# First attention: query products over 64 rows, and the values of two units made back to back at every second step

## The chip, the core and the metric

The kernel runs on one core of a Trainium2 chip. The metric is the device time of one execution in microseconds (us), the median of three runs. The core has four compute engines that work at the same time, each through its own instructions in order: TensorE (PE in the rows; its weight loads, which run beside the matmuls, are PEld), VectorE (DVE), ScalarE (ACT) and GpSimd (POOL). SyncE (SP) issues DMAs. Engines wait for each other through semaphores, counters that an instruction raises when it is done.

## What is computed

The program is two layers of cross attention and expert networks on `x` of 32 blocks of 64 x 256. The change lies in the first attention alone:

```python
x = x + _L0_xattn_ref(_layernorm(x, axis=-1), ctx_2048, W_q, W_kv, W_out, b_out)

xs, cs = swapaxes(x, 1, 2), swapaxes(context, 1, 2)   # (32, 256, 64)
q, (k, v) = xs @ W_q, split(cs @ W_kv, 2)             # 8 heads of 64
attn = softmax(einsum('bhqd,bhkd->bhqk', q * scale, k))
out = einsum('bhqk,bhkd->bhqd', attn, v)
return swapaxes(out.reshape(b, n, 512) @ W_out + b_out, 1, 2)
```

Each of the 32 blocks has 256 queries, 256 keys, 8 heads and a model width of 64. The first expert network, the second attention and the second expert network follow; the change does not touch them.

## The kernel before

**Tiles and units.** `x_all` holds the blocks in 16 tiles; a tile is two blocks, block b in rows 64b to 64b+63. W_q and W_k are multiplied together ahead of the loop (`score_w`), and W_v with W_out (`out_w`), so a head needs one product of 64 rows on the query side, the scores against the raw context, the values from the raw context, and a last product for the output. A **unit** is one block (b = unit % 2) and one pair of heads; a tile has 8 units, the phase 128.

**What one unit needs**, in order, with the line that the profile gives:

- PE project (L406): queries into `ps_q`, 2 matmuls of 128 x 256. The normalised rows are split in a high and a low float32r part. For block b, `x_split` holds the high part in that block's 64 rows and the low part in the other 64, and `score_w` has the weights twice, so the first matmul over 128 rows adds high and low at once, and the second adds the weights' low part.
- ACT keep_q_high (L520, CAST) and DVE part_q (L568): `q_split`, high and low.
- PE score (L431): 12 matmuls into `ps_s`, 64 rows each, in pairs: one half of the array for each of the two heads. `ps_s` has two buffers.
- DVE maxima (L575), ACT exponents (L527, four ACTIVATEs, each with a read of its sum), DVE denominators (L594, RECIPROCAL), POOL normalise (L364, 128 x 1024).
- PE turn_probs (L448): 16 transposes of 64 x 64 into `ps_pT`, which has one buffer; ACT copies one half of it out (L536) and DVE the other (L582), into `probs_T` (in the rows: `o_w`, whose room it borrows), two buffers.
- PE values (L462): 4 matmul instructions (8 records) with 64 columns of weights into `ps_o`; the result is copied to `heads` by ACT for odd units (L542) and by DVE for even ones (L588).

After a tile's last unit, PE output (L477) makes 8 matmul instructions (16 records) into the second half of `ps_q`; DVE update (L601) adds them to `x_all`. Once a tile PE also transposes the context (L416), copied by ACT (L514).

**Order.** Every engine runs a hand-written `step(i, j)`, one step for each unit, and the steps of different units are staggered. In step j each engine does, in this order:

- PE: score(j), with its last two matmuls held until the probabilities of j-4 are normalised and both copies of unit j-5 are out of `ps_pT`; turn_probs(j-4); project(j+3); values(j-5). In a step that has an output, project(j+3) comes behind it.
- ACT: keep_q_high(j+2); exponents(j-1); copy_turned(j-4); for odd j copy_heads(j-5).
- DVE: part_q(j+2); maxima(j); denominators(j-1); copy_turned(j-4); for even j copy_heads(j-5).
- POOL: normalise(j), and at fixed steps of a tile the splitting of the next tile's context and rows (part_context, centre_rows, scale_rows, part_rows).

Score(j) also waits until exponents(j-2) are done, since both use the same buffer of `ps_s`. The rows on PE name each instruction's rows and columns of the array: 128\*128 for project, 64\*128 for score and turn_probs, 128\*64 for values and output.

Of the kernel before, what the change touches and what calls it, by code (L numbers as in the profile page):

```python
# [13 lines left out]
P = 128  # L14
# [235 lines left out]
def first_attention(nc, ctx_in, ctx_tile, ctx_twice, ctx_loaded, x_all, stats, mean_var, rstd, ident, score_w, out_w, bias0, room, prefetch, zero_picked):  # L250
    with ExitStack() as ctx:
# [21 lines left out]
        ps_o = s.ps("ps_o", [P, D])  # L273
# [32 lines left out]

        with nc.Block() as block:
# [14 lines left out]
            def _(pool):  # L322
# [11 lines left out]
                def centre_rows(i, j):  # L334
                    t = tile_of(i, j)
                    wait(pool, x_parted, 2 * (t - 1))
# [10 lines left out]
                def part_rows(i, j, b):  # L347
                    t, k = tile_of(i, j), j // UNITS % 2
                    own, other = slice(b * S, (b + 1) * S), slice((1 - b) * S, (2 - b) * S)
                    pool.wait_ge(xn_ready, t + 1)  # L350
                    wait(pool, q_done, UNITS * (t - 1))
                    nc.gpsimd.tensor_tensor(x_split[own, k, b, :], xn[own, k, :], one[own].to_broadcast([S, D]),
                                            ALU.mult).then_inc(x_high, 1)
                    pool.wait_ge(x_high, 2 * t + b + 1)

                    nc.gpsimd.tensor_tensor(x_split[other, k, b, :], xn[own, k, :], x_split[own, k, b, :],  # L356
                                            ALU.subtract).then_inc(x_parted, 1)
                    pool.wait_ge(x_parted, 2 * t + b + 1)
# [8 lines left out]
                def step(i, j):  # L367
# [22 lines left out]
                for b in range(2):  # L390
                    part_rows(0, 0, b)
# [2115 lines left out]
```

## Time and profile before

| | us |
|---|---|
| median of three runs (1278.04 to 1278.32) | 1278.06 |
| the profiled execution | 1278.64 |
| its span, first to last instruction | 1276.8 |
| PE busy, of the span | 1164.9 (91%) |
| DVE busy | 889.2 (70%) |
| ACT busy | 828.1 (65%) |
| POOL busy | 755.1 (59%) |

The first attention runs from about 20 us to 449 us of the span. PE's matmul records overlap: a matmul is shown until its result has landed, while the next has started. So the time that a group takes on PE is read from its start to the start of the next group, not from its duration. The same holds in small for ACT and DVE, where an instruction can start about 0.1 us before the record of the one ahead of it ends. Steps of 2.8 to 3.1 us repeat through the phase; a tile of 8 steps with its output is some 25.5 us.

### The profile page before, as it was taken

The numbers are of one execution on the slowest core, as the hardware profiler recorded it, in microseconds if no ns is written. First come the engines' busy times: TensorE is split into PE (matmuls) and PEld (weight loads), VectorE is DVE, ScalarE is ACT, GpSimd is POOL, SyncE is SP. The second block draws the span as 40 slices with busy tenths as digits, with TensorE's granted clock in tenths as the row PEclk, the third lists the DMA queues.
The fourth block names the chain that finished last, engine by engine and source line by source line (L and its number), as shares of the span: only waits on it lengthen the run. The fifth ranks groups of instructions, "written<-read, shape, count | busy, mean of one in ns | idle before, by whom it ended". The sixth has DMA issues, their size and how long they took to land. (4 is left out here: it accounts for less than half of the span.)

```text
span 1276.8 us, 32051 instructions
## 1 busy us (share of the span) xinstructions
PE 1164.9 (91%) x9974; PEld 973.6 (76%) x9974; DVE 889.2 (70%) x1998; ACT 828.1 (65%) x2794; POOL 755.1 (59%) x674
## 2 busy tenths in 40 slices
PE   2999999999999979998679999999999999849993
PEld 1677777777777678777568999899898999849893
DVE  3777778777778654347577778778787778745554
ACT  0888889888888743343466766666666666615552
POOL 2788888888888533005166667576767667441036
PEclk9999999999999959999799999999999999969997
DMA  7941221122111061112000000000000001403356
GB/s 224 306 125 52 78 70 49 49 74 74 49 49 51 2 227 68 58 54 69 8 5 5 10 5 22 6 22 4 21 4 21 8 13 57 114 29 109 109 160 193
DMA packets 76179, 84.66 MB, mean 66 GB/s; under 512 B 7126, under 2 KB 71613, under 8 KB 75830
## 3 DMA queue, kind: packets, MB, share of 16 engines
q1 hardware_dynamic: 71478, 70.98, 17.6%
q0 software_dynamic: 4608, 12.52, 3.2%
q8 instruction: 49, 0.80, 0.3%
q14 instruction: 44, 0.36, 0.1%
HBM read 46.06 MB, written 37.49 MB: 65 GB/s over the span
## 5 line engine op out<-in xcount | busy, mean ns | idle before, releaser
L364 POOL TENSOR_TENSOR probs<-probs,rden 128x1024 f32<-128x1024 f32 x128 | 242.4, 1894 | 67.1 <-DVE rden L594 60.4
L527 ACT ACTIVATE probs<-ps_s,neg_max 128x256 f32<-128x256 f32 x512 | 240.9, 514 | 0.4 <-DVE neg_max L575 0.3
L1722 PE MATMUL a_ps_p<-second_parts,a_rowsT_high 128*128 128x512 f32 x512 | 174.9, 423 | 3.6 <-DVE a_sin L1963 2.2
L1658 POOL TENSOR_TENSOR a_cos<-a_cos,a_sin 128x512 f32<-128x512 f32 x96 | 125.9, 1312 | 69.4 <-DVE a_sin L1963 68.5
L1872 ACT ACTIVATE a_probs<-a_ps_s,a_neg_max 128x128 f32<-128x128 f32 x256 | 90.7, 366 | 107.9 <-DVE a_neg_max L1970 107.9
L575 DVE TENSOR_REDUCE neg_max<-ps_s 128x4 f32<-128x1024 f32 x128 | 155.7, 1216 | 4.4 <-PE ps_s L431 4.3
L431 PEld LDWEIGHTS ps_s<-ctx_split,q_split 64*128 64x128 f32 x1536 | 105.5, 189 | 50.1 <-issue 45.6
L462 PE MATMUL ps_o<-o_w,ctx_T 128*64 128x256 f32 x1024 | 138.8, 392 | 0.6 <-ACT heads L542 0.6
L431 PE MATMUL ps_s<-ctx_split,q_split 64*128 64x256 f32 x1536 | 134.7, 305 | 2.6 <-ACT probs L527 2.6
L527 ACT ACTIVATION_READ_ACCUMULATOR probs<-ps_s,neg_max 128x1 f32 x512 | 125.4, 245 | 0.0
L1668 POOL TENSOR_TENSOR a_probs<-a_probs,a_rden 128x512 f32<-128x512 f32 x64 | 66.7, 1043 | 94.9 <-DVE a_rden L1976 94.7
L1661 POOL TENSOR_TENSOR a_cos<-a_cos,a_inv_rms 128x512 f32<-128x512 f32 x96 | 101.6, 1058 | 7.5
L1722 PEld LDWEIGHTS a_ps_p<-second_parts,a_rowsT_high 128*128 128x128 f32 x512 | 89.6, 193 | 17.3 <-issue 3.0
L1722 PE MATMUL a_ps_p<-second_parts,a_rowsT_low 128*128 128x512 f32 x256 | 101.8, 398 | 0.0
L462 PEld LDWEIGHTS ps_o<-o_w,ctx_T 128*64 128x64 f32 x1024 | 62.3, 136 | 35.0 <-ACT o_w L536 1.0
L568 DVE TENSOR_TENSOR q_split<-ps_q,q_split 128x256 fp32r<-128x256 f32 x128 | 53.6, 419 | 48.9 <-ACT q_split L520 48.8
L582 DVE COPY o_w<-ps_pT 128x512 f32<-128x512 f32 x128 | 86.0, 672 | 1.7 <-PE ps_pT L448 1.7
L448 PE MATMUL ps_pT<-ident,probs 64*128 64x64 f32 x2048 | 85.3, 222 | 1.5 <-DVE o_w L582 1.5
L536 ACT COPY o_w<-ps_pT 128x512 f32<-128x512 f32 x128 | 81.6, 637 | 3.4 <-PE ps_pT L448 3.4
L448 PEld LDWEIGHTS ps_pT<-ident,probs 64*128 64x128 f32 x2048 | 79.9, 138 | 3.1 <-issue 2.7
L406 PE MATMUL ps_q<-x_split,score_w 128*128 128x256 f32 x256 | 65.4, 338 | 13.9 <-POOL x_split L356 6.7
L1953 DVE TENSOR_REDUCE a_mean_sq<-a_square 128x4 f32<-128x512 f32 x96 | 65.4, 682 | 17.6 <-ACT a_square L1843 17.0
(325 smaller groups left out, 3128.6 us busy)
## 6 DMA issues: line engine op xcount, KB each, us to landing
picked_rows<-zero SPq DMA_DIRECT2D x16, 1152.0 KB, 5.0
a_rows<-picked_rows SPq DMA_DIRECT2D x46, 128.0 KB, 2.0
picked_rows<-e_y SPq DMA_DIRECT2D x46, 128.0 KB, 1.7
w<-L_ffn_W SPq DMA_DIRECT2D x4, 1408.0 KB, 11.6
ctx_twice<-ctx SPq DMA_DIRECT2D x32, 128.0 KB, 2.7
x_all<-x SPq DMA_DIRECT2D x4, 512.0 KB, 5.7
ctx_tile<-ctx SPq DMA_DIRECT2D x16, 128.0 KB, 2.1
w<-L_ffn_W SPq DMA_DIRECT2D x2, 1024.0 KB, 15.8
```

Source lines behind the costliest of these rows:

```text
L364: nc.gpsimd.tensor_tensor(p3, p3, rden[:, j % 4, :].unsqueeze(2).to_broadcast([P, 4, D]), ALU.mult).then_inc(probs_ready, 1)
L431: last = nc.tensor.matmul(ps_s[:, j % 2, 2 * r + qb, :], q_split[own, j % 4, qp, qb * P:(qb + 1) * P], ctx_split[own, k, b, cp, :], start= ...
L448: last = nc.tensor.transpose(ps_pT[:, half, 4 * r + 2 * kb + qb, :], probs[own, j % 4, 2 * r + qb, kb * P:(kb + 1) * P], ident[own, own])
L462: last = nc.tensor.matmul(ps_o[r * E0:(r + 1) * E0, :], ctx_T[:, k, kb, b * E0:(b + 1) * E0], probs_T[:, j % 2, r, kb, :], start=(kb == 0) ...
L527: last = nc.scalar.activation(probs[:, j % 4, c, :], ps_s[:, j % 2, c, :], ACT.Exp, bias=neg_max[:, j % 4, c:c + 1], scale=1.0, accum_out= ...
L536: nc.scalar.copy(halves_T[:, j % 2, 0], ps_pT[:, 0]).then_inc(turned_a, 1)
L575: nc.vector.tensor_reduce(neg_max[:, j % 4, :], ps_s[:, j % 2], AX.X, ALU.max, negate=True).then_inc(max_ready, 1)
L582: nc.vector.tensor_copy(halves_T[:, j % 2, 1], ps_pT[:, 1]).then_inc(turned_d, 1)
L1658: nc.gpsimd.tensor_tensor(turned_cos[:, n], turned_cos[:, n], turned_sin[:, n], ALU.add).then_inc(summed_up, 1)
L1661: nc.gpsimd.tensor_tensor(turned_cos[:, n], turned_cos[:, n], inv_rms[:, 2 * (j % 2) + n, :].unsqueeze(2).to_broadcast([P, HG, DH]), ALU.m ...
L1722: last = nc.tensor.matmul(ps_p[n][:], rowsT[r][:, k, source, c, :], weights[w][:, c, :], start=(m == 0), stop=(m == 5))
L1872: last = nc.scalar.activation(probs[:, m, a, :], ps_s[:, a, :], ACT.Exp, bias=neg_max[:, m, a:a + 1], scale=1.0, accum_out=den[:, m, a:a + 1])
```

## The change

Three things are changed.

- **Project** takes 64 rows, those of its own block, of both operands. The low part of the rows now lies in the same rows as the high part, so three matmuls (high x high, low x high, high x low) take the place of two.
- **Values** are made for two units at a time, at every second step, ahead of turn_probs: at even j, values of units j-6 and j-5, 8 matmul instructions into `ps_o`, now two units wide. `heads` is copied for two units at once, 128 x 512, by ACT for every second pair (steps j % 4 == 2) and by DVE for the others (j % 4 == 0).
- **POOL** splits a tile's rows with two instructions of 128 x 256 (`keep_rows_high` in step 2, `part_rows` in step 3) where it had four of 64 x 256.

```diff
-        ps_o = s.ps("ps_o", [P, D])
+        ps_o = s.ps("ps_o", [P, 2, D])
...
-                def part_rows(i, j, b):
+                def keep_rows_high(i, j):
...
+                    nc.gpsimd.tensor_tensor(x_split[:, k, 0, :], xn[:, k, :], one[:].to_broadcast([P, D]), ALU.mult).then_inc(x_high, 1)
+
+                def part_rows(i, j):
+                    t, k = tile_of(i, j), j // UNITS % 2
+                    pool.wait_ge(x_high, t + 1)
+                    nc.gpsimd.tensor_tensor(x_split[:, k, 1, :], xn[:, k, :], x_split[:, k, 0, :], ALU.subtract).then_inc(x_parted, 1)
...
-                    for b in range(2):
-                        if j % UNITS == 2 + b and exists(i, j + UNITS - 2 - b):
-                            pool.wait_ge(probs_ready, BODY0 * i + j + 1)
-                            part_rows(i, j + UNITS - 2 - b, b)
+                    if j % UNITS in (2, 3) and exists(i, j + UNITS - j % UNITS):
+                        pool.wait_ge(probs_ready, BODY0 * i + j + 1)
+                        (keep_rows_high, part_rows)[j % UNITS - 2](i, j + UNITS - j % UNITS)
...
-                    pe.wait_ge(x_parted, 2 * t + b + 1)
+                    pe.wait_ge(x_parted, t + 1)
...
-                    for part in range(2):
-                        last = nc.tensor.matmul(ps_q[:, 0, :], score_w[:, j // 2 % 4, part, :], x_split[:, k, b, :],
-                                                start=(part == 0), stop=(part == 1))
+                    own = slice(b * E0, (b + 1) * E0)
+                    for n, (xp, wp) in enumerate(((0, 0), (1, 0), (0, 1))):
+                        last = nc.tensor.matmul(ps_q[:, 0, :], score_w[own, j // 2 % 4, wp, :], x_split[own, k, xp, :],
+                                                start=(n == 0), stop=(n == 2))
...
                 def values(i, j):
 
-                    g, k, b = BODY0 * i + j, j // UNITS % 2, j % 2
-                    pe.wait_ge(turned_a, g + 1)
-                    pe.wait_ge(turned_d, g + 1)
+                    k, own_pair = j // UNITS % 2, j // 2 % 2
+                    pe.wait_ge(turned_a, BODY0 * i + j + 2)
+                    pe.wait_ge(turned_d, BODY0 * i + j + 2)
                     pe.wait_ge(ctxT_ready, tile_of(i, j) + 1)
...
@@ -484,6 +486,8 @@
...
+                    if j % 2 == 0 and exists(i, j - 6):
+                        values(i, j - 6)
                     if exists(i, j - 4):
                         turn_probs(i, j - 4)
...
-                    if exists(i, j - 5):
-                        values(i, j - 5)
...
@@ -532,14 +534,13 @@
                 def copy_turned(i, j):
                     g = BODY0 * i + j
                     act.wait_ge(turned, g + 1)
-                    wait(act, pv_done, g - 1)
+                    wait(act, pv_done, pair_of(i, j))
...
-                    nc.scalar.copy(heads[j // UNITS % 2][:, b, j // 2 % 4, :], ps_o[:]).then_inc(heads_a, 1)
+                    act.wait_ge(pv_done, pair_of(i, j) + 1)
+                    wait(act, out_done, tile_of(i, j) - 1)
+                    nc.scalar.copy(heads[j // UNITS % 2][:, :, j // 2 % 4, :], ps_o[:]).then_inc(heads_a, 1)
...
-                    if j % 2 == 1 and exists(i, j - 5):
-                        copy_heads(i, j - 5)
+                    if j % 4 == 2 and exists(i, j - 6):
+                        copy_heads(i, j - 6)
...
-                    if j % 2 == 0 and exists(i, j - 5):
-                        copy_heads(i, j - 5)
+                    if j % 4 == 0 and exists(i, j - 6):
+                        copy_heads(i, j - 6)
```

How this moves PE's work shows in its list of instructions. Before, one step of the first tile, from a score to the values behind it (`ps_s` scores, `ps_pT` turned probabilities, `ps_q` queries, `ps_o` values; lines of the kernel before):

```order
L431 MATMUL ps_s<-ctx_split,q_split 128x256 [waits exp_ready,ctx_parted,q_ready]
L431 MATMUL ps_s<-ctx_split,q_split 128x256 x9
L431 MATMUL ps_s<-ctx_split,q_split 128x256 [waits turned_copied_by_dve,turned_copied_by_act,probs_ready]
L431 MATMUL ps_s<-ctx_split,q_split 128x256
L448 MATMUL ps_pT<-ident,probs 128x64 x16
L406 MATMUL ps_q<-x_split,score_w 128x256 [waits q_ready,x_parted]
L406 MATMUL ps_q<-x_split,score_w 128x256
L462 MATMUL ps_o<-o_w,ctx_T 64x256 [waits ctxT_ready,heads_copied_by_dve,turned_copied_by_dve,turned_copied_by_act]
L462 MATMUL ps_o<-o_w,ctx_T 64x256 x3
```

The same place of the changed kernel, an even step and the start of the odd one behind it (lines of the changed kernel):

```order
L432 MATMUL ps_s<-ctx_split,q_split 128x256 [waits exp_ready,ctx_parted,q_ready]
L432 MATMUL ps_s<-ctx_split,q_split 128x256 x9
L432 MATMUL ps_s<-ctx_split,q_split 128x256 [waits turned_copied_by_dve,turned_copied_by_act,probs_ready]
L432 MATMUL ps_s<-ctx_split,q_split 128x256
L464 MATMUL ps_o<-o_w,ctx_T 64x256 [waits ctxT_ready,heads_copied_by_act,turned_copied_by_dve,turned_copied_by_act]
L464 MATMUL ps_o<-o_w,ctx_T 64x256 x7
L449 MATMUL ps_pT<-ident,probs 128x64 x16
L407 MATMUL ps_q<-x_split,score_w 128x256 [waits q_ready,x_parted]
L407 MATMUL ps_q<-x_split,score_w 128x256 x2
L432 MATMUL ps_s<-ctx_split,q_split 128x256 [waits exp_ready,ctx_parted,q_ready]
```

The values of two units now stand between score and turn_probs, in every second step, and the project has three matmuls.

On ACT, before, from the copy of a turned half over the copy of `heads` to the next step (`o_w` is `probs_T`):

```order
L536 COPY o_w<-ps_pT 128x8x64 [waits pv_done,probs_turned]
L542 COPY heads<-ps_o 128x256 [waits pv_done]
L520 CAST q_split<-ps_q 128x256 [waits scores_done,q_done]
L527 ACTIVATE probs,den<-ps_s,neg_max 128x256 [waits probs_turned,max_ready]
L527 ACTIVATE probs,den<-ps_s,neg_max 128x256 x3
L536 COPY o_w<-ps_pT 128x8x64 [waits pv_done,probs_turned]
L520 CAST q_split<-ps_q 128x256 [waits scores_done,q_done]
```

The same place of ACT in the changed kernel:

```order
L538 COPY o_w<-ps_pT 128x8x64 [waits pv_done,probs_turned]
L543 COPY heads<-ps_o 128x2x256 [waits pv_done]
L522 CAST q_split<-ps_q 128x256 [waits scores_done,q_done]
L529 ACTIVATE probs,den<-ps_s,neg_max 128x256 [waits probs_turned,max_ready]
L529 ACTIVATE probs,den<-ps_s,neg_max 128x256 x3
L538 COPY o_w<-ps_pT 128x8x64 [waits pv_done,probs_turned]
```

ACT's order stays: the copy of the turned half, the copy of `heads` where there is one (now in every fourth step, twice as wide), the CAST, and only then the next exponents.

## Rows read from the trace of the kernel before

**Rows 1.** Timeline of PE: start us, us until the last ends, line, operation, count.

```profile
242.77 1.17 PE L431 MATMUL ps_s<-ctx_split,q_split 64*128 64x256 f32 x12
243.75 0.68 PE L448 MATMUL ps_pT<-ident,probs 64*128 64x64 f32 x16
...
244.80 1.08 PE L462 MATMUL ps_o<-o_w,ctx_T 128*64 128x256 f32 x8
245.81 0.98 PE L431 MATMUL ps_s<-ctx_split,q_split 64*128 64x256 f32 x12
246.63 0.65 PE L448 MATMUL ps_pT<-ident,probs 64*128 64x64 f32 x16
247.21 0.50 PE L406 MATMUL ps_q<-x_split,score_w 128*128 128x256 f32 x2
247.64 1.08 PE L462 MATMUL ps_o<-o_w,ctx_T 128*64 128x256 f32 x8
248.66 1.09 PE L431 MATMUL ps_s<-ctx_split,q_split 64*128 64x256 f32 x12
249.56 0.68 PE L448 MATMUL ps_pT<-ident,probs 64*128 64x64 f32 x16
...
251.09 1.90 PE L477 MATMUL ps_q<-heads,out_w 128*64 128x256 f32 x16
252.91 0.50 PE L406 MATMUL ps_q<-x_split,score_w 128*128 128x256 f32 x2
```

**Rows 2.** Timeline of ACT in the same steps.

```profile
242.37 0.23 ACT L527 ACTIVATION_READ_ACCUMULATOR probs<-ps_s,neg_max 128x1 f32 x1
242.47 0.62 ACT L536 COPY o_w<-ps_pT 128x512 f32<-128x512 f32 x1
242.93 0.42 ACT L520 CAST q_split<-ps_q 128x256 fp32r<-128x256 f32 x1
243.20 0.54 ACT L527 ACTIVATE probs<-ps_s,neg_max 128x256 f32<-128x256 f32 x1
...
244.91 0.28 ACT L527 ACTIVATION_READ_ACCUMULATOR probs<-ps_s,neg_max 128x1 f32 x1
...
245.93 0.37 ACT L542 COPY heads<-ps_o 128x256 f32<-128x256 f32 x1 [0.26 <-PE ps_o L462]
...
246.46 0.49 ACT L527 ACTIVATE probs<-ps_s,neg_max 128x256 f32<-128x256 f32 x1
```

**Rows 3.** Timeline of DVE: its copy of the turned half, and the next maximum.

```profile
242.73 0.68 DVE L582 COPY o_w<-ps_pT 128x512 f32<-128x512 f32 x1
...
243.99 1.22 DVE L575 TENSOR_REDUCE neg_max<-ps_s 128x4 f32<-128x1024 f32 x1
```

**Rows 4.** Waits of ACT from 100 to 440 us: in total, times, longest.

```profile
ACT o_w L536 <- PE ps_pT L448: 0.8, 1, 0.8
```

**Rows 5.** Timeline of PE: the first tile's output and the one 14 tiles later.

```profile
71.72 1.90 PE L477 MATMUL ps_q<-o_w,out_w 128*64 128x256 f32 x16
...
429.72 1.90 PE L477 MATMUL ps_q<-o_w,out_w 128*64 128x256 f32 x16
```

**Rows 6.** Timeline of PE in the second attention: products without a change of shape.

```profile
763.29 0.28 PE L1779 MATMUL a_ps_y<-o_high,a_heads_high 128*128 128x256 f32 x1
763.41 0.28 PE L1779 MATMUL a_ps_y<-o_high,a_heads_low 128*128 128x256 f32 x1
```

**Rows 7.** Timeline at the phase's end: turned probabilities behind values, on PE and ACT.

```profile
441.36 0.71 PE L448 MATMUL ps_pT<-ident,probs 64*128 64x64 f32 x16
442.00 1.08 PE L462 MATMUL ps_o<-o_w,ctx_T 128*64 128x256 f32 x8
...
442.11 0.59 ACT L536 COPY o_w<-ps_pT 128x512 f32<-128x512 f32 x1 [0.26 <-PE ps_pT L448]
```

**Rows 8.** Timeline at the phase's start: a score of PE that waited for ACT.

```profile
42.97 0.98 PE L431 MATMUL ps_s<-ctx_split,q_split 64*128 64x256 f32 x12 [0.78 <-ACT probs L527]
```

**Rows 9.** Busy time by stretch: PE, PEld, DVE, ACT, POOL, granted clock, DMA share, GB/s.

```profile
200.00:250.00 50.00, 49.23 (x635) 36.12 (x632) 38.90 (x75) 43.76 (x167) 41.84 (x36) 1.00 0.19 63
```

More of the change, by code:

```diff
@@ L305, in tile_of, with pair_of @@
             return 2 * i + j // UNITS
+        def pair_of(i, j):
+            return BODY0 // 2 * i + j // 2
         with nc.Block() as block:
@@ L335, in centre_rows @@
                     t = tile_of(i, j)
-                    wait(pool, x_parted, 2 * (t - 1))
+                    wait(pool, x_parted, t - 1)
                     mean = mean_var[:, t, 0:1] if isinstance(t, int) else mean_var[:, bass.ds(t, 1), 0:1].rearrange("p a o -> p (a o)")
@@ L389, in _ @@
                 pool.wait_ge(ctx_parted, 2)
-                for b in range(2):
-                    part_rows(0, 0, b)
+                keep_rows_high(0, 0)
+                part_rows(0, 0)
                 turn.run(pool, step)
@@ L453, in values @@
                 def values(i, j):
-                    g, k, b = BODY0 * i + j, j // UNITS % 2, j % 2
-                    pe.wait_ge(turned_a, g + 1)
-                    pe.wait_ge(turned_d, g + 1)
+                    k, own_pair = j // UNITS % 2, j // 2 % 2
+                    pe.wait_ge(turned_a, BODY0 * i + j + 2)
+                    pe.wait_ge(turned_d, BODY0 * i + j + 2)
                     pe.wait_ge(ctxT_ready, tile_of(i, j) + 1)
-                    wait(pe, heads_d if b == 0 else heads_a, UNITS * i + (j + b) // 2)
-                    for kb in range(2):
-                        for r in range(2):
-                            last = nc.tensor.matmul(ps_o[r * E0:(r + 1) * E0, :],
-                                                    ctx_T[:, k, kb, b * E0:(b + 1) * E0],
-                                                    probs_T[:, j % 2, r, kb, :], start=(kb == 0), stop=(kb == 1),
-                                                    skip_group_check=True)
+                    wait(pe, heads_a if own_pair else heads_d, BODY0 // 4 * i + (j // 2 + own_pair) // 2)
+                    for b in range(2):
+                        for kb in range(2):
+                            for r in range(2):
+                                last = nc.tensor.matmul(ps_o[r * E0:(r + 1) * E0, b, :],
+                                                        ctx_T[:, k, kb, b * E0:(b + 1) * E0],
+                                                        probs_T[:, b, r, kb, :], start=(kb == 0), stop=(kb == 1),
+                                                        skip_group_check=True)
                     last.then_inc(pv_done, 1)
@@ L470, in output @@
                     t = tile_of(i, j)
-                    pe.wait_ge(heads_a, UNITS // 2 * (t + 1))
-                    pe.wait_ge(heads_d, UNITS // 2 * (t + 1))
+                    pe.wait_ge(heads_a, UNITS // 4 * (t + 1))
+                    pe.wait_ge(heads_d, UNITS // 4 * (t + 1))
                     wait(pe, x_updated, t)
@@ L512, in copy_context @@
                     act.wait_ge(q_done, 1 if isinstance(t, int) and t == 0 else BODY0 * i + j + 3)
-                    wait(act, pv_done, UNITS * (t - 1))
+                    wait(act, pv_done, UNITS // 2 * (t - 1))
                     nc.scalar.copy(ctx_T[:, j // UNITS % 2].rearrange("p k c -> p (k c)"), ps_q[:, 1, :]).then_inc(ctxT_ready, 1)
@@ L580, in copy_turned @@
                     dve.wait_ge(turned, g + 1)
-                    wait(dve, pv_done, g - 1)
+                    wait(dve, pv_done, pair_of(i, j))
                     nc.vector.tensor_copy(halves_T[:, j % 2, 1], ps_pT[:, 1]).then_inc(turned_d, 1)
                 def copy_heads(i, j):
-                    t, b = tile_of(i, j), j % 2
-                    dve.wait_ge(pv_done, BODY0 * i + j + 1)
-                    wait(dve, out_done, t - 1)
-                    nc.vector.tensor_copy(heads[j // UNITS % 2][:, b, j // 2 % 4, :], ps_o[:]).then_inc(heads_d, 1)
+                    dve.wait_ge(pv_done, pair_of(i, j) + 1)
+                    wait(dve, out_done, tile_of(i, j) - 1)
+                    nc.vector.tensor_copy(heads[j // UNITS % 2][:, :, j // 2 % 4, :], ps_o[:]).then_inc(heads_d, 1)
                 def denominators(i, j):
```

10 lines of the change are left out of this document (removed).

## The prediction

> **What bounds the kernel now.** I read three views: the busy time by stretch, to see how full each engine is; the timeline of PE over a few steps, for what a step costs; and the timelines of ACT and DVE beside it, for who waits for whom. In 50 us of the middle PE is busy for 49.23, ACT for 43.76, POOL for 41.84 and DVE for 38.90, at the full clock (1.00, so 2.4 GHz) [rows 9]. PE looks like the only limit. But the starts on PE show two lengths of step. One goes 245.81 score, 246.63 turn, 247.21 project, 247.64 values, 248.66 next score: 0.82 + 0.58 + 0.43 + 1.02 = 2.85 us. The one ahead of it starts at 242.77 and ends at 245.81, 3.04 us, and its turn starts 0.98 behind the score instead of 0.82 [rows 1]. That score was held.
>
> By what, ACT and DVE show. Exponents end at 242.37 + 0.23 = 242.60 [rows 2]; DVE's copy of the turned half, which stands behind the reciprocal of just these sums, runs from 242.73 to 243.41 [rows 3]; the last pair of score matmuls waits for it, and turn_probs starts at 243.75 [rows 1]. So from the end of the exponents to the end of a held score: **1.15 us**. Then a whole cycle, from a held turn to the next one at every second step: turn 243.75 to values 244.80, 1.05; values to ACT's copy of heads at 245.93, 1.13; to the exponents at 246.46, 0.53; exponents, 243.20 to 244.91 + 0.28, 1.99; and 1.15. The sum is 5.85, and the trace has 249.56 - 243.75 = 5.81 [rows 1, 2]. So the kernel stands on two legs: PE needs 2 x 2.85 = 5.70 for two steps, and this cycle 5.8. A change that unloads PE gains nothing unless the cycle gets shorter too.
>
> The yardstick: outputs of the first and of the fifteenth tile start at 71.72 and 429.72 [rows 5], 14 tiles in 358.0, or **25.57 us a tile**.
>
> **The change on PE alone.** A tile's shapes on the array: score and turn 64\*128, project 128\*128, values 128\*64, so three changes of shape in each step. Removed is what they cost. Project's two matmuls take 0.43 [rows 1], where products of the same width without a change of shape start 0.12 apart [rows 6]: 0.24, so 0.19 goes. Score is 12 matmuls, two at a time on the two halves, 6 x 0.12 = 0.72 against 0.82, so 0.10 goes. For the values I need 16 records back to back: the output is the same form in the same number and takes 252.91 - 251.09 = 1.82, and two separate units 2 x 1.02 = 2.04 [rows 1]. The values change shape on the way in as well, which the output does not; I take 1.88. Added is one matmul per project, 0.12, so project is 0.36. The turn behind the values now changes shape; the phase's end has just this, 441.36 to 442.00, 0.64 instead of 0.58 [rows 7].
>
> Odd step: 0.72 + 0.58 + 0.36 = 1.66. Even step: 0.72 + 1.88 + 0.64 + 0.36 = 3.60. Together 5.26 for 5.70: PE alone would gain 0.44 on every pair.
>
> Here a page speaks. The first rows say: project costs 0.19 more than its matmuls. The Trainium skill, "TensorEngine Tiling (Array Packing)", Key Properties, has that changing the tiling mode drains the TensorE. The trace agrees, and by that rule alone this change gains, which is rival A below.
>
> **The change on the cycle.** ACT works in order: exponents(j-1), copy_turned(j-4), copy_heads, CAST(j+3), exponents(j). Now the turn(j-4) of an even step stands behind 1.88 us of values, and ACT's copy waits for it with the exponents of unit j queued behind the copy. Score(j+2) needs exponents(j), and the next values stand behind that score. That closes a cycle over two steps:
>
> - values of two units: 1.88
> - turn until ACT's copy starts, behind values: 442.11 - 441.36 = 0.75 [rows 7]
> - copy to CAST, 242.47 to 242.93: 0.46; CAST to exponents, to 243.20: 0.27 [rows 2]
> - exponents to the last sum: 1.99 [rows 2]
> - from there to the end of the held score, reciprocal and DVE's copy in between: 1.15 [rows 1 to 3]
>
> That is **6.50 us**. At j % 4 == 2 ACT also copies heads between the copy and the CAST, 128 x 512, the size of its other copy, so 0.46 more: **6.96**. Each is over PE's 5.26 and over today's 5.81. The present cycle holds one unit of values, this one two, and they come ahead of the turn; what left it is project, which now runs beside the copy.
>
> Is anything in it earlier than I think? The score may start once the last sum is in, and PE's own example of such a wait is in rows 8. Between the end of DVE's copy at 243.41 and the turn at 243.75 lie 0.34, of which the last pair of matmuls is 0.12 to 0.2; so a signal takes 0.15 to 0.2. The first ten matmuls are then done 0.15 + 5 x 0.12 = 0.75 after the last sum, while DVE's copy ends 0.81 after it [rows 3]: the held end decides, and without it 0.2 would go. CAST needs project(j+3), which ends at 1.88 + 0.64 + 0.24 + 0.28 (a lone matmul's record [rows 6]) = 3.04 in the cycle; ACT reaches CAST at 1.88 + 0.75 + 0.46 = 3.09. It just fits. In the odd step, exponents(j+1) want maxima(j+1): score(j+1) ends near 3.9, DVE's 1.22 of maximum [rows 3] brings 5.2 or 5.4, and ACT gets there at 5.95. POOL has 16% to spare already [rows 9] and gets two instructions fewer per tile. Its x_parted now rises in its step 3 for both blocks, where the first block's rose in step 2; PE asks for it two steps later, behind the output. I put both at nothing; if that cover failed, PE would wait once a tile ahead of a project that ACT's CAST wants.
>
> **The output.** It stands in an odd step, where PE now has time. In that pair: values 1.88, turn 0.64, project 0.36, score 0.72, turn 0.58, output 1.82 + 0.05 for its change of shape, project 0.36, score 0.72 = 7.13 to the next values, where the cycle alone gives 6.50. So the output costs 0.63, not the 1.8 of today. The once-a-tile context transposes (0.2) and ACT's copy of them lie in idle time.
>
> **Sum.** Two pairs at 6.50, two at 6.96, output 0.63: 27.55 a tile, against 25.57: +1.98. There are 14 tiles between the outputs, and eight steps with values ahead of the first: 15 x 1.98 = 29.7. At the start six steps have no values and run as now. At the end turns no longer alternate with one unit of values each (441.36 to 442.00 to the next turn is 0.64 + 1.0), worth about -1. So +29 on the profiled execution's 1278.64 (span 1276.8 and 1.84 around it): 1307.6. The median of before is 0.6 lower, so **1307 us**.
>
> **Rivals.** *A, PE is the bound after all.* Then a tile is 4 x 5.26 + 1.87 + 0.2 = 23.1 and the change gains 2.5 on each of 15.5 tiles: 1240. For it speaks PE's 98% [rows 9]; against it that a cycle worked out in the same manner gives today's 5.81 within 0.04, and that ACT's order is unchanged. It decides at one point: whether ACT's copy behind the turn waits. Today that wait is 0.8 us in all of 340 [rows 4].
>
> *B, the three project matmuls do not overlap their weight loads.* They all sit on the same 64 rows. The nearest rows for and against: project's own 0.43 for two, 0.22 each, and 0.12 each where the shape stays [rows 1, 6]. With 0.22 a project is 0.64. CAST then waits until 3.3 instead of 3.09 in the pairs without ACT's heads (+0.25), and the output pair has two projects in it (+0.56, in place of its own 0.25): +0.8 a tile, 1320. The Trainium skill, "TensorE: Matmul & The Clock Gate", Part 3: Packing small matmuls, has that LDWEIGHTS overlaps with matmuls in flight only when the row group differs. By that rule B would be the forecast. Rows 6 speak against it: 0.12 apart, all on the same 128 rows, with a 128-column load each; so I keep 0.36.
>
> *C, no change.* The two legs give and take: if DVE's held end and ACT's wide copy both turned out to lie beside the cycle (-0.2 and -0.46 on half the pairs), a tile would be 25.8: 1281.
>
> *D, the clock.* PE would be idle for 1.2 to 1.7 of 6.5 to 7 us. If the granted clock fell to 1.2 GHz, PE's 5.26 would double to 10.5 and the phase would take over 200 us more. Against it: in the phase's start PE waited 0.78 ahead of a score, and that took 0.98, as in the middle at the full clock [rows 1, 8].
>
> **How the numbers follow.** Forecast 1307, chance 0.67, with its own range from 1296 (DVE's part not on the way, 0.2 x 4 a tile) to 1318 (0.15 more in each pair for waits between engines that I have rounded off). B 0.15, A 0.12, C 0.04, D 0.02. From 1294 to 1326 leaves A, C, D and some of the edges out, 0.2. Faster by over 0.2% (about what a measurement of this kernel can tell from no change) is A, 0.12, and a little of C; within it 0.03; slower the rest, 0.84.
>
> **What would show it.** In the changed profile: PE busy near 85% from 100 to 440 us, values in groups of 16 lasting 1.9 from start to start, project 0.36 (B: 0.6), the score held by DVE's copy in even steps; ACT's copy of the turned half waiting 1.3 us for the transposes in every even step, some 60 us from 100 to 440; no more wait of ACT for `ps_o`; starts of values 6.5 and 7.0 apart in turn. If ACT does not wait there and values start 5.3 apart, A holds. If the values' 16 records take 2.04, everything shifts by 0.16 a pair, 10 us up. What would break the whole: an order on ACT or PE other than the one written, or PE's idle time under 5%.

## The result

| kernel | median us | runs | ratio to before, 95% interval |
|---|---|---|---|
| before | 1278.19 | 4 | |
| changed | 1344.58 (1342.63 to 1345.16) | 4 | 1.0514, 1.0496 to 1.0532 |

The change makes the kernel 66 us slower. The forecast was slower, by 29 us, with a range up to 1326: the side was right, the size was not. The span of the profiled execution is 1343.1 us, 66.3 more than before. One thing in the text on the kernel before has to be put right: ACT copies `heads` for the even units, in odd steps, and DVE for the odd ones. No number hangs on it.

Busy times and the granted clock of the changed kernel, from its page (the clock row in 40 slices of the span):

```profile
PE 1197.5 (89%) x10102; PEld 1001.4 (75%) x10102; DVE 898.0 (67%) x1966; ACT 827.0 (62%) x2762; POOL 735.2 (55%) x642
...
PEclk9999999999999996899989999999999999979997
```

PE's own busy time even grew, from 1164.9 to 1197.5; part of that is a lower clock, as shown below. The stretch that answers to [rows 9], with the same columns:

```profile
200.00:250.00 50.00, 45.80 (x542) 33.57 (x542) 35.55 (x62) 39.41 (x146) 33.98 (x28) 0.95 0.19 63
```

PE is busy for 45.80 of 50 us instead of 49.23, and the mean granted clock is 0.95 instead of 1.00. Where the time came from, the outputs tell, as in [rows 5]. Timeline of PE, outputs of the first and of the fifteenth tile:

```profile
76.93 1.95 PE L479 MATMUL ps_q<-o_w,out_w 128*64 128x256 f32 x16
...
486.33 1.95 PE L479 MATMUL ps_q<-o_w,out_w 128*64 128x256 f32 x16
```

The 14 tiles between them take 409.4 us, 29.24 each, where they took 25.57: 51.4 of the 66.3 us. Another 5.2 us are lost ahead of the first output, 8.6 from the fifteenth output to the last (17.26 before, 25.85 now), and 1.1 in all that follows the phase.

**The cycle.** Timeline of PE: the values of two units, what stands behind them, and the next two values:

```profile
257.23 1.95 PE L464 MATMUL ps_o<-o_w,ctx_T 128*64 128x256 f32 x16
259.11 0.71 PE L449 MATMUL ps_pT<-ident,probs 64*128 64x64 f32 x16
...
264.38 1.95 PE L464 MATMUL ps_o<-o_w,ctx_T 128*64 128x256 f32 x16
...
269.94 1.19 PE L432 MATMUL ps_s<-ctx_split,q_split 64*128 64x256 f32 x12 [0.52 <-ACT probs L529]
271.05 1.95 PE L464 MATMUL ps_o<-o_w,ctx_T 128*64 128x256 f32 x16
```

The 16 records of the values take 1.88 from start to start, as forecast. Values start 7.15 and 6.67 apart, where 6.96 and 6.50 were forecast, and in these two rounds the score waits for the exponents. A tile has four rounds; in the one with the output nothing is held, and it takes 7.44 and 7.52 in turn where the clock is full. The last sum of ACT ahead of the values at 248.11, and ACT behind those at 257.23:

```profile
246.60 0.24 ACT L529 ACTIVATION_READ_ACCUMULATOR probs<-ps_s,neg_max 128x1 f32 x1
...
248.11 3.34 PE L464 MATMUL ps_o<-o_w,ctx_T 128*64 128x256 f32 x16
...
259.93 0.59 ACT L538 COPY o_w<-ps_pT 128x512 f32<-128x512 f32 x1 [1.09 <-PE ps_pT L449]
260.42 0.59 ACT L543 COPY heads<-ps_o 128x512 f32<-128x512 f32 x1
260.89 0.39 ACT L522 CAST q_split<-ps_q 128x256 fp32r<-128x256 f32 x1
261.16 0.50 ACT L529 ACTIVATE probs<-ps_s,neg_max 128x256 f32<-128x256 f32 x1
...
262.88 0.24 ACT L529 ACTIVATION_READ_ACCUMULATOR probs<-ps_s,neg_max 128x1 f32 x1
```

Link by link: values to ACT's copy, 257.23 to 259.93, 2.70 (forecast 1.88 + 0.75 = 2.63); copy to heads 0.49, to the CAST 0.47, to the exponents 0.27 (0.46, 0.46, 0.27); exponents to the end of the last sum, 261.16 to 262.88 + 0.24, 1.96 (1.99); from there to the values at 264.38, 1.26 (1.15), and in the round ahead, from 246.84 to 248.11, 1.27. The six links add up to the 7.15 measured. ACT's waits from 100 to 460 us, which answer to [rows 4], and PE's:

```profile
ACT o_w L538 <- PE ps_pT L449: 70.0, 49, 3.0
...
PE ps_s L432 <- ACT probs L529: 22.7, 37, 0.9
```

ACT's copy of the turned half waits in every even step, 70.0 us in all, where it was 0.8 in a stretch nearly as long; and then PE waits for ACT's exponents, 37 times in some 12 tiles, so in three rounds of four.

**The clock.** One group of values stands out above: the one at 248.11 lasts 3.34 instead of 1.95. Busy time in single microseconds around it (PE, PEld, DVE, ACT, POOL, clock, DMA share, GB/s):

```profile
246.00:247.00 1.00, 0.15 (x4) 0.04 (x2) 0.72 (x3) 1.00 (x5) 0.00 (x0) 1.00 0.00 0
247.00:248.00 1.00, 1.00 (x12) 0.85 (x12) 1.00 (x3) 1.00 (x5) 0.87 (x1) 1.00 0.00 0
248.00:249.00 1.00, 1.00 (x8) 0.59 (x8) 0.83 (x2) 1.00 (x6) 1.00 (x1) 0.75 0.00 0
249.00:250.00 1.00, 1.00 (x8) 0.54 (x6) 0.62 (x2) 0.43 (x2) 0.84 (x3) 0.50 0.00 0
250.00:251.00 1.00, 1.00 (x8) 0.44 (x4) 0.00 (x0) 0.00 (x0) 1.00 (x1) 0.50 0.00 0
251.00:252.00 1.00, 1.00 (x16) 0.62 (x14) 0.00 (x0) 0.00 (x0) 0.92 (x2) 0.54 0.00 0
252.00:253.00 1.00, 1.00 (x22) 1.00 (x19) 0.57 (x1) 0.58 (x2) 0.47 (x1) 1.00 0.00 0
```

PE sat idle for 0.85 us, worked for over a microsecond, and then the granted clock went to half, 1.2 GHz, for about 3 us. This happens in some tiles and not in others: the 14 intervals between outputs are 28.34 to 28.51 (seven) or 29.95 to 30.13 (seven). So a plain tile is 28.43 on the mean of the former, and a stretch at half clock costs some 1.6 us. In the middle, then, 40 us come from the plain tile (2.86 x 14) and 11.4 us from the clock ((29.24 - 28.43) x 14).

### The profile page after: what moved, and what is told of

The parts are those of the page before. It is cut to its first block and busy times, and to the rows that moved or that the text cites. A ratio compares the mean times of both kernels' runs of the same rounds, so it can differ in the third digit from the quotient of the medians.

```text
span 1343.1 us, 32011 instructions
## 1 busy us (share of the span) xinstructions
PE 1197.5 (89%) x10102; PEld 1001.4 (75%) x10102; DVE 898.0 (67%) x1966; ACT 827.0 (62%) x2762; POOL 735.2 (55%) x642
## 5 line engine op out<-in xcount | busy, mean ns | idle before, releaser
L432 PE MATMUL ps_s<-ctx_split,q_split 64*128 64x256 f32 x1536 | 177.8, 308 | 29.9 <-ACT probs L529 29.3
L432 PEld LDWEIGHTS ps_s<-ctx_split,q_split 64*128 64x128 f32 x1536 | 140.5, 191 | 52.2 <-issue 33.9
L538 ACT COPY o_w<-ps_pT 128x512 f32<-128x512 f32 x128 | 77.3, 604 | 96.7 <-PE ps_pT L449 96.7
L464 PEld LDWEIGHTS ps_o<-o_w,ctx_T 128*64 128x64 f32 x1024 | 74.7, 148 | 46.0 <-issue 13.3
L449 PE MATMUL ps_pT<-ident,probs 64*128 64x64 f32 x2048 | 90.5, 227 | 1.8 <-POOL probs L365 0.9
L407 PE MATMUL ps_q<-x_split,score_w 64*128 64x256 f32 x384 | 80.2, 316 | 12.1 <-POOL x_split L359 7.3
```

Source lines behind the costliest of these rows:

```text
L407: last = nc.tensor.matmul(ps_q[:, 0, :], score_w[own, j // 2 % 4, wp, :], x_split[own, k, xp, :], start=(n == 0), stop=(n == 2))
L432: last = nc.tensor.matmul(ps_s[:, j % 2, 2 * r + qb, :], q_split[own, j % 4, qp, qb * P:(qb + 1) * P], ctx_split[own, k, b, cp, :], start= ...
L449: last = nc.tensor.transpose(ps_pT[:, half, 4 * r + 2 * kb + qb, :], probs[own, j % 4, 2 * r + qb, kb * P:(kb + 1) * P], ident[own, own])
L464: last = nc.tensor.matmul(ps_o[r * E0:(r + 1) * E0, b, :], ctx_T[:, k, kb, b * E0:(b + 1) * E0], probs_T[:, b, r, kb, :], start=(kb == 0), ...
```

## The experiments

Theory T: a cycle runs through the values, the transposes behind them, ACT's copy, its exponents and the held score, and the pairing doubles the values in it. Rival P: PE's own work, the 64-row project or the paired values, is dearer than what it replaces. Rival K: the half-clock stretches are what costs. Runs is the number of measurements behind the median; four of one kernel differ by up to 5 us, so of single ones smaller differences say nothing. The time per tile is that of 14 tiles between outputs, by PE's timeline, as above.

| run | what differs | us | runs | us a tile |
|---|---|---|---|---|
| v1_project_only | before, 64-row project | 1288.44 | 4 | 25.99 |
| v2_pairs_only | changed, old project | 1339.99 | 1 | 28.76 |
| v3_heads_on_dve | changed, heads by DVE | 1324.15 | 1 | 27.70 |
| v4_project_thrice | changed, project x3 in odd steps | 1343.40 | 1 | 29.13 |
| v13_fill_but_output | the same, but once behind an output | 1333.30 | 1 | 28.43 |
| v5_values_last | changed, values behind project | 1367.36 | 1 | 30.83 |
| v7_values_first_four | changed, four units in probs_T | 1339.06 | 1 | 29.08 |
| v6_values_last_four | both | 1316.70 | 1 | 27.71 |
| v9_last_four_heads_later | both, heads a step later | 1293.62 | 4 | 26.28 |
| x6_single_ahead | before, values ahead of the turn | 1292.98 | 4 | 26.23 |
| x7_single_ahead_64 | the same, 64-row project | 1296.66 | 4 | 26.39 |
| x1_before_heads_dve | before, heads by DVE | 1266.97 | 4 | 24.77 |

### Each half alone

v1_project_only is the kernel before with the diff's lines for project and for POOL, and nothing of the values:

```diff
-                    for part in range(2):
-                        last = nc.tensor.matmul(ps_q[:, 0, :], score_w[:, j // 2 % 4, part, :], x_split[:, k, b, :],
...
+                    own = slice(b * E0, (b + 1) * E0)
+                    for n, (xp, wp) in enumerate(((0, 0), (1, 0), (0, 1))):
+                        last = nc.tensor.matmul(ps_q[:, 0, :], score_w[own, j // 2 % 4, wp, :], x_split[own, k, xp, :],
...
```

> The kernel before with the 64-row project and its three matmuls alone; values as before, one unit in each step. Theory T (a cycle through ACT sets the pace: in the kernel before from the values of an odd unit over ACT's copy of heads to the next held score, 5.81 us for two steps): project is 0.07 shorter in that cycle, 5.75 a pair, so 1270 to 1277 us. Theory P (the 64-row project is what costs, because three matmuls on one half of the array go slowly): slower than 1278, by 0.25 us on each of 128 units, 1300 or more.

v2_pairs_only is the other half: the changed kernel with these lines as they were.

> The changed kernel with the old project, two matmuls over 128 rows, and the old splitting on GpSimd. Theory T: project lies beside the cycle (values 1.88, turn until ACT's copy 0.75, copy and CAST 0.73, exponents 1.99, to the end of the held score 1.27), so the time stays within 8 us of 1344. Theory P (64-row project): it falls by 20 us or more.

v2 is at 1339.99 us, and its tiles without a stretch at half clock are 28.35 to 28.56, the changed kernel's 28.34 to 28.51. So the pairing makes nearly all of the loss, as T has it. v1 is slower than before, 1288.44, ratio 1.0072 (1.0049 to 1.0095): T's forecast of a small gain fell, and P has some truth, though less than half of what it named. Timeline of PE in v1, two steps in the middle, and then behind an output:

```profile
245.98 0.66 PE L446 MATMUL ps_pT<-ident,probs 64*128 64x64 f32 x16
246.52 0.61 PE L404 MATMUL ps_q<-x_split,score_w 64*128 64x256 f32 x3
247.06 1.08 PE L460 MATMUL ps_o<-o_w,ctx_T 128*64 128x256 f32 x8
...
248.98 0.68 PE L446 MATMUL ps_pT<-ident,probs 64*128 64x64 f32 x16
249.45 0.60 PE L404 MATMUL ps_q<-x_split,score_w 64*128 64x256 f32 x3
249.98 1.08 PE L460 MATMUL ps_o<-o_w,ctx_T 128*64 128x256 f32 x8
...
258.08 0.39 PE L404 MATMUL ps_q<-x_split,score_w 64*128 64x256 f32 x1
...
260.14 0.62 PE L404 MATMUL ps_q<-x_split,score_w 64*128 64x256 f32 x3 [0.24 <-DVE q_split L566]
...
263.10 0.44 PE L414 MATMUL ps_q<-ident,ctx_tile 128*128 128x128 f32 x2
263.47 0.62 PE L404 MATMUL ps_q<-x_split,score_w 64*128 64x256 f32 x3
```

From turn to values it is 1.08 and 1.00, where the old form has 1.01 and 1.05 [rows 1]. So the three matmuls without a change of shape ahead of them, but with one behind, take what two with a change on either side took: the 0.07 that I counted as won for each project (0.19 off, 0.12 on) does not come.

What a tile loses, it loses in two of its steps, read from values to values. Across the output it is 255.34 to 260.69, 5.35, and in the kernel before 250.17 to 255.28, 5.11. There the next project waits for DVE's part of the queries (0.24), and from project to project it is 2.06 (258.08 to 260.14) for 1.94 (252.91 [rows 1] to 254.85). The step behind takes 3.33 for 3.02. It has the transposes of the context, which are 128\*128: before, project had their shape and stood 0.20 behind them (257.70, 257.89); now it changes the shape there, 0.37 (263.10 to 263.47), and from it to the values it is 0.55 for 0.41. Later steps give back 0.14. That the third matmul is on the chain project, CAST, part_q, next project across the output is argued only.

### The cycle, shortened and lengthened

v3_heads_on_dve: ACT's wide copy leaves the cycle.

```diff
...
-                    if j % 4 == 2 and exists(i, j - 6):
-                        copy_heads(i, j - 6)
...
-                    if j % 4 == 0 and exists(i, j - 6):
+                    if j % 2 == 0 and exists(i, j - 6):
                         copy_heads(i, j - 6)
```

> The changed kernel with VectorE copying heads for every pair, ScalarE for none. Theory T: ScalarE's wide copy is 0.48 us in the cycle of every second pair (7.15 instead of 6.67), so two pairs of a tile shorten by it: 0.96 x 15 = 14 us less, 1325 to 1335, plain tiles near 27.5. Rival (PE's own work sets the pace): no change, or slower by what VectorE's copy delays its maxima.

v5_values_last: the values behind project, `probs_T` as it was, so the copies wait for the values themselves.

```diff
-                    if j % 2 == 0 and exists(i, j - 6):
-                        values(i, j - 6)
                     if exists(i, j - 4):
                         turn_probs(i, j - 4)
...
                         project(i, j + 3)
+                    if j % 2 == 0 and exists(i, j - 6):
+                        values(i, j - 6)
```

> The changed kernel with the values of two units behind project instead of ahead of the turned probabilities, in the same steps; probs_T keeps two units, so ACT's and DVE's copies of the turned halves now wait for these values themselves. Theory T: the values are still in the cycle, now with turn 0.58, project 0.36 and values 1.95 ahead of the copy: 6.9 and 7.4 us a pair, so 1345 to 1370 us. Rival (only the place ahead of the turn costs): under 1300 us.

v3 takes 1324.15 us, just under T's range, and all its tiles are 27.58 to 27.77: 0.7 less than a plain tile of the changed kernel, where 0.96 was forecast. No tile has the extra 1.6 either, so of the 20 us some 10 come from the shorter cycle and the rest from the clock. v5 takes 1367.36, as T has it; its shortest tiles are 29.69, 1.3 longer. An instruction of ACT taken out of the cycle moves the whole, and moving the values without a free buffer only makes it worse. P has no place for either.

### Position and buffers

v7_values_first_four gives `probs_T` a second pair of units, in `q_w`, which is free in this phase.

```diff
+        probs_T = [probs_T, room2[:, 0, :].rearrange("p (u r k n) -> p u r k n", u=2, r=2, k=2)]
...
-                    wait(act, pv_done, pair_of(i, j))
+                    wait(act, pv_done, pair_of(i, j) - 1)
```

> The changed kernel with four units in probs_T instead of two (the second pair in a tile of weights that is free in this phase), order as in the change. Theory T: the copy waits for the transposes, not for a buffer, so nothing changes: 1344 within 5 us. Rival (the double buffer makes the wait): under 1310 us.

v6_values_last_four is v7 with the values moved as in v5.

> The changed kernel with the values behind project and four units in probs_T, so neither the transposes nor their copies wait for values. ScalarE still copies heads in the same step, so at every second pair its queue waits for the values there. Theory T: those pairs keep a cycle like that of the kernel before with two units in it, about 6.8; the others fall to what PE or ScalarE need, 5.4: a tile of 4 pairs near 24.4 and the output 1 to 1.8, so 1278 to 1300 us. Rival P (PE's own work sets the pace): 1340.

v9_last_four_heads_later is v6 with the copies of heads in the step behind.

```diff
-                    if j % 4 == 2 and exists(i, j - 6):
-                        copy_heads(i, j - 6)
+                    if j % 4 == 3 and exists(i, j - 7):
+                        copy_heads(i, j - 7)
...
+                    if j % 4 == 1 and exists(i, j - 7):
+                        copy_heads(i, j - 7)
...
```

> As the kernel with values behind project and four units in probs_T, and the copies of heads one step later (ScalarE at the end of the odd step, VectorE at its start), so that nobody waits for the values of two units. Theory T: no cycle goes through the values any more; PE's 5.3 to 5.5 or ScalarE's 5.33 a pair remain, a tile of 23.3 to 24.8 with its output: 1240 to 1268 us, faster than the kernel before. Rival P (the 64-row project and the paired values are dearer for PE than what they replace): 1278 or more.

v7 changes nothing in a plain tile (28.33 to 28.49), so the buffer alone is not the matter. With both, v6 falls to 27.71 a tile, and with the copies out of the way v9 falls to 26.28, 1293.62 us. In the direction of T, each of the two removes part of the loss, but both ended above T's ranges, and v9 is still slower than before (1.011, 1.0088 to 1.0132). P's forecast for v9, 1278 or more, came in, but its reason does not hold alone, as PE still waits: it is busy for 94.45 us of the 100 from 200 to 300. Why, v9's timelines of ACT and PE show:

```profile
247.19 1.95 PE L465 MATMUL ps_o<-o_w,ctx_T 128*64 128x256 f32 x16
...
249.88 0.66 PE L450 MATMUL ps_pT<-ident,probs 64*128 64x64 f32 x16
...
250.58 0.59 ACT L539 COPY q_w<-ps_pT 128x512 f32<-128x512 f32 x1 [0.86 <-PE ps_pT L450]
...
252.12 0.39 PE L433 MATMUL ps_s<-ctx_split,q_split 64*128 64x256 f32 x2 [0.58 <-DVE q_w L584]
...
253.34 1.95 PE L465 MATMUL ps_o<-q_w,ctx_T 128*64 128x256 f32 x16
```

Now the odd step's score and transposes stand behind the values, and ACT waits for them there (0.86); later PE's held score waits for DVE's copy behind those exponents (0.58). Each waits for the other once in two steps, and this pair takes 6.15 (247.19 to 253.34), of which PE is busy for 5.57. My reading is that 1.9 us in one piece is more than the buffers between these engines (two of `ps_s`, one of `ps_pT`) can bridge; that is argued only, as more buffers there were not tried.

### One unit in each step, in the new place

x6_single_ahead moves the values of one unit ahead of the turn, in the kernel before; x7_single_ahead_64 has the 64-row project as well.

```diff
+                    if exists(i, j - 5):
+                        values(i, j - 5)
                     if exists(i, j - 4):
                         turn_probs(i, j - 4)
...
-                    if exists(i, j - 5):
-                        values(i, j - 5)
```

> The kernel before with the values of one unit in each step moved ahead of the turned probabilities (the place of the change, without the pairing and with the old project). Theory T (the doubling makes the cycle of 6.7 us, since 1.9 us of values every second step hold ScalarE's copy; one unit of 1.0 in each step does not): no cycle above PE's own work, which has a change of shape more, about 2.9 a step: 1270 to 1290 us. Rival (the place ahead of the turn is what costs): 1320 or more.

> As the kernel with one unit's values ahead of the turned probabilities, with the 64-row project: score, turn and project then share one shape and only the values change it, twice in a step. Theory T: PE 0.72 + 1.01 + 0.64 + 0.47 = 2.8 to 2.84 a step, ScalarE waits for nobody but behind the output: a tile of 24.6 to 25.4, less by ScalarE's heads: 1262 to 1278 us. Rival P (the 64-row project costs what it did alone, 0.4 a tile and more): 1280 to 1290.

The timeline of PE in x6 over one step:

```profile
245.43 0.98 PE L431 MATMUL ps_s<-ctx_split,q_split 64*128 64x256 f32 x12
246.34 1.08 PE L462 MATMUL ps_o<-o_w,ctx_T 128*64 128x256 f32 x8
247.35 0.71 PE L448 MATMUL ps_pT<-ident,probs 64*128 64x64 f32 x16
247.99 0.50 PE L406 MATMUL ps_q<-x_split,score_w 128*128 128x256 f32 x2
248.43 0.99 PE L431 MATMUL ps_s<-ctx_split,q_split 64*128 64x256 f32 x12
```

A step is 3.00 instead of 2.85, all of it PE: score to values 0.91 where score to turn was 0.82, and 0.64 instead of 0.58 for the turn behind values. x6 ends at 1292.98, a little above what I gave it, and far from 1344: the place ahead of the turn costs 0.15 a step, with a change of shape at both ends of the values, and the doubling makes the rest. In x6 and x7 PE is busy for 100 and 99.85 us from 200 to 300, so there its own work is the limit. x7 should have gained by two changes of shape fewer, 1262 to 1278 by T; it is at 1296.66, 26.39 a tile against 26.23, above P's 1280 to 1290 as well. So here too the 64-row project gives nothing back. The 0.09 of score to values is also most of what the forecast's 1.15 lacked: it was read where a turn follows the held score, and 1.27 was measured where values do.

### Idle time and the clock

v4_project_thrice gives PE work in its idle time: the same product three times over.

```diff
-                    for n, (xp, wp) in enumerate(((0, 0), (1, 0), (0, 1))):
+                    for n, (xp, wp) in enumerate(((0, 0), (1, 0), (0, 1)) * (3 if j % 2 == 0 else 1)):
...
```

> The changed kernel with the project of every odd step made three times over (the same product, so PE has 0.7 us more work where it would sit idle ahead of the next score). Theory T with clock K (the half-clock stretches of 1.6 us in about half of the tiles come from PE sitting idle): PE's added work lies in its idle time, the stretches go, 1344 - 7 x 1.6 - some at the end: 1322 to 1335, plain tiles still 28.4. Rival P (PE's own work sets the pace): slower by 0.7 us on each of 62 pairs, 1385.

v13_fill_but_output has `3 if j % 2 == 0 and j % UNITS else 1` there, so that the one behind an output is made once.

> The changed kernel with the project of odd steps made three times over, but once behind an output, where it lies on the path (the run with all of them threefold had tiles of 29.1 without any half-clock stretch, 0.7 over the plain 28.4). Theory T with clock K: tiles of 28.4 to 28.5, all of them, since PE hardly sits idle and the clock stays at full: 1344 - 7 x 1.6 = 1333 within 4 us. Rival (the added matmuls are on the path elsewhere too): 1340 or more.

v4 had no gain, 1343.40: its tiles are 28.98 to 29.21, none with the extra 1.6, but each longer by 0.7, about what the six matmuls behind the output take at 0.12 each. v13 keeps those off and is at 1333.30, with tiles of 28.27 to 28.51. Busy time in it from 200 to 300 us:

```profile
200.00:300.00 100.00, 98.48 (x1225) 76.25 (x1224) 72.81 (x127) 80.05 (x296) 70.25 (x55) 1.00 0.18 61
```

PE is busy 98% and the clock is 1.00. Work that nobody needs makes the kernel 11 us faster, and these are the 11 us of the seven stretches at half clock, gone with PE's idle time. So K is right for these; the plain tile of 28.4 stays.

What the clock needs is not settled by this. v6 keeps a clock of 1.00 from 100 to 460 us though PE is busy for 91.59 us of the 100 from 200 to 300 and waits up to 0.9 for ACT, and v3 keeps it at 94.65; the changed kernel, at 92.58, does not. So neither the length of the waits nor the share of busy time tells these runs apart, and what does stays open.

### The kernel before, with its cycle cut

x1_before_heads_dve lets DVE copy heads for every unit in the kernel before:

```diff
-                    wait(pe, heads_d if b == 0 else heads_a, UNITS * i + (j + b) // 2)
+                    wait(pe, heads_d, g)
...
-                    if j % 2 == 1 and exists(i, j - 5):
-                        copy_heads(i, j - 5)
...
-                    if j % 2 == 0 and exists(i, j - 5):
+                    if exists(i, j - 5):
                         copy_heads(i, j - 5)
```

> The kernel before with VectorE copying heads of every unit, ScalarE of none. The reading of the kernel before was that it stands on two legs: PE's 5.70 us for two steps, and a cycle of 5.81 in which ScalarE waits for the values and copies heads. Theory T: without that wait the cycle is under PE's 5.70, so the held scores go: 0.1 to 0.17 a pair, 25.57 down to 24.9 to 25.2 a tile, 1268 to 1275 us. Rival (PE alone is the limit and the held scores cost nothing): 1278 within 2.

It is faster than both kernels: 1266.97 us, ratio 0.9905 (0.9888 to 0.9921). Its busy time, and one of its steps up to the next score:

```profile
200.00:300.00 100.00, 99.93 (x1312) 73.91 (x1312) 87.32 (x172) 87.42 (x329) 86.96 (x73) 1.00 0.19 63
```

```profile
252.33 0.98 PE L431 MATMUL ps_s<-ctx_split,q_split 64*128 64x256 f32 x12
253.15 0.65 PE L448 MATMUL ps_pT<-ident,probs 64*128 64x64 f32 x16
...
255.18 0.97 PE L431 MATMUL ps_s<-ctx_split,q_split 64*128 64x256 f32 x12
```

This step takes 2.85, no score here is held, and PE is busy for 99.93 of 100 us. The 5.81 read off the trace was a real limit, beside PE's 5.70. A tile gained 0.80, more than the 4 x 0.17 at most that I gave it.

## Why the prediction was right, and where it was wrong

**Right: the bound.** The kernel before stands on two legs. x1 shows the second: with the cycle cut, PE is busy throughout and the kernel 12 us faster. That unloading PE gains nothing while the cycle stands was not put to the test alone, since no run made PE's work alone lighter.

**Right: the cycle and its links.** ACT waits for the transposes behind the values (70.0 us), values take 1.88, the wide copy is 0.47 in every second round. The held end decides as forecast: in the changed kernel it is 1.11 from the held score to the values (269.94 to 271.05), in x6, where nothing is held, 0.91. Shortened, lengthened and opened, the cycle moved the time each time to the side that it said, though not always by as much.

**Wrong: what a plain tile costs.** 28.43 was measured for 27.55, so 12 us in 14 tiles. The terms: 1.15 from the last sum to the end of the held score is 1.26 when values follow, since score and values differ in shape (the way into the values was counted inside their 1.88, and 0.1 of it comes ahead of their first record); values to ACT's copy 2.70 for 2.63. Together that is 0.17 to 0.19 in each of the three pairs without an output, 0.55 of the 0.88. The pair with the output took 7.44 or 7.52 for 7.13. The latter can be read in v13, from the values at 243.05 to those at 250.57, with PE busy for all of it. Project and score follow each other in one shape there, for which I added 0.36 and 0.72, 1.08: behind the output they take 249.32 to 250.57, 1.25, and behind the first turn 1.36. Timeline of PE:

```profile
249.32 0.38 PE L407 MATMUL ps_q<-x_split,score_w 64*128 64x256 f32 x1
249.33 0.38 PE L432 MATMUL ps_s<-ctx_split,q_split 64*128 64x256 f32 x1
249.54 0.28 PE L407 MATMUL ps_q<-x_split,score_w 64*128 64x256 f32 x1
249.55 0.38 PE L432 MATMUL ps_s<-ctx_split,q_split 64*128 64x256 f32 x1
...
250.57 1.95 PE L464 MATMUL ps_o<-o_w,ctx_T 128*64 128x256 f32 x16
```

**Wrong: PE's own 5.26.** The same pair gives an estimate of PE's work without the output: 7.52 - 1.88 = 5.64 for two units, and v9's pair has PE busy for 5.57. The prediction had 5.26, and the kernel before 5.70. So of the 0.44 that PE was to gain, some 0.1 came. This moved the forecast only in the output's pair, as the cycle is longer elsewhere. But with 5.64 rival A's own tile would be 4 x 5.64 + 1.87 + 0.2 = 24.6 instead of 23.1, and T's ranges for v6, v9 and x7 are too low in part for the same reason.

**Wrong: the clock.** Rival D was priced as all or nothing, half clock throughout for over 200 us, and so got 0.02. What came was a stretch of some 3 us in half of the tiles, 11 us in the middle, and three more such stretches at the ends. The sum had nothing for it. The row that I held against it showed one wait of 0.78 without a fall; it said nothing of waits of 0.4 to 0.9 in three pairs of four.

**Wrong: the ends of the phase.** I put 2 us on the steps ahead of the first output and -1 on the end. They are 5.2 and 8.6, and 1.1 came behind the phase, which I can't explain. Part of it is the clock again. One group of values ahead of the first output and two behind the fifteenth run at half clock, the latter behind waits for the turned halves; timeline of PE:

```profile
70.88 3.60 PE L464 MATMUL ps_o<-o_w,ctx_T 128*64 128x256 f32 x16
...
501.10 3.61 PE L464 MATMUL ps_o<-o_w,ctx_T 128*64 128x256 f32 x16 [1.09 <-DVE o_w L583]
...
507.77 3.58 PE L464 MATMUL ps_o<-o_w,ctx_T 128*64 128x256 f32 x16 [0.83 <-ACT o_w L538]
```

At some 1.6 each they are 5 us. At the end nothing else is left for PE, so a burst of two units has no cover at all, and there I had expected a gain of 1. The 37 us between the forecast's 29 and the 66 of the span are then 12 for the plain tiles, 11 + 5 for ten stretches at half clock, and 9 for the rest of the two ends and what follows the phase.

**Rival A** (PE is the bound) fell: ACT waited where it decides. **Rival B** fell as well: in v13 nine project matmuls on the same 64 rows stand in a group of 1.33 us, so 0.13 apart:

```profile
240.46 1.33 PE L407 MATMUL ps_q<-x_split,score_w 64*128 64x256 f32 x9
```

The rule of the Trainium skill that B leaned on ("TensorE: Matmul & The Clock Gate", Part 3: LDWEIGHTS overlaps with matmuls in flight only when the row group differs) does not hold for these; by it they would be 0.22 apart, as two of them with their changes of shape were [rows 1]. The measurement decides.

The Trainium skill has that changing the tiling mode drains the TensorE ("TensorEngine Tiling (Array Packing)", Key Properties). The 0.91 against 0.82 behind the score agrees. But the price sits at places where I had not put it: of my 0.44 us of gain on PE for a pair, 0.14 came from the two projects (0.19 off and 0.12 on, each), and v1 and x7 show that this part does not come; and in v1 the project has a change of shape behind the context's transposes that it did not have before.

## What to carry to other kernels

Two steps' work in one piece saves changes of shape on the engine that makes it (here some 0.1 us of 5.70, by the estimate above), and what stands behind it in that engine's order waits for the whole piece; look first whether another engine, in order, waits for what now stands behind that piece. When an engine's steps alternate in length (2.85 and 3.04 here), something other than its own work holds it in the long ones: find that cycle link by link, since taking one small copy out of it (x1) gave more than a rewrite of the busy engine's work. And when a change makes TensorE wait in every round, give the clock a term of its own: here it was some 16 us of 66.

## What the hardware showed that I had not expected

- With waits of 0.4 to 0.9 us in three pairs of four, and PE busy for 92.58 us of 100, stretches of about 3 us at a granted clock of 0.50 came in seven of 14 tiles; with PE busy 98% by added work there was none. In v6 there was none either, at 91.59 of 100 and waits as long.
- A product on 64 rows and the scores behind it interleave record by record (249.32, 249.33, 249.54, 249.55 above) when both have the same shape, and still take 1.25 together (1.36 between two turns), longer than the 1.08 of their matmuls, or pairs of matmuls, one behind the other at 0.12.
- Dropping a change of shape ahead of the 64-row project gave nothing: from turn to values 1.00 to 1.08 in v1, where it was 1.01 and 1.05. A change of shape that it brought, behind the context's transposes, took 0.37 where 0.20 was.
